# A vision layer with attention and a recurrence: the output projection with the roles of its two operands exchanged, the biases in one row, and a new order of loads and steps

## What was changed

The projection takes the output weights as the stationary operand, in two halves of 128 output columns, and the attention result as the moving one (as many columns as the group has rows). The result then lies with features on partitions; ScalarE copies it to `projected` in float32, and a new step `lay` transposes it back on TensorE, from where VectorE adds it to `hown`. The biases of the gates, the projection and the last layer are one row (`rowb`), loaded by two transfers; the last one is added by a matmul against ones instead of by VectorE. The token bias has a transfer and a semaphore of its own. The order of loads and of the steps on all four engines is another one.

```diff
-LOADS = ("x0 tok0 tok1 x1 small x2 v0 v1 x3 q0 q1 x4 k0 own0 k1 x5 own1 x6 own2 out0 out1 x7 own3 ffn0 ffn1 "
-         "x8 own4 rec0 rec1 x9 own5 ") + " ".join(f"x{p} own{p - 4}" for p in range(10, PAIRS)) + " own28 own29 own30 own31"
+LOADS = ("x0 tok0 tok1 x1 x2 x3 tokb x4 v0 v1 own0 own1 q0 own2 x5 q1 small k0 k1 x6 x7 out0 out1 own3 own4 ffn0 x8 "
...
             def small():
-                for t, b in ((tokb, tok_b), (ffnbo, ffn_bo)):
-                    sp.dma_start(t[:], b.partition_broadcast(P)).then_inc(ld_small, 16)
                 sp.dma_start(c0[:], in_c).then_inc(ld_small, 16)
+                sp.wait_ge(zeroed, 1)
                 for row in (0, LOW_ROW):
-                    sp.dma_start(gateb_f[row:row + 1, 0:GATES], gate_b).then_inc(ld_small, 16)
-                    sp.dma_start(gateb_f[row:row + 1, GATES:GATES + DIM], out_b).then_inc(ld_small, 16)
+                    sp.dma_start(rowb_f[row:row + 1, :], row_b).then_inc(ld_small, 16)
...
+                elif load == "tokb":
+                    sp.dma_start(tokb[:], tok_b.partition_broadcast(P)).then_inc(ld_tokb, 16)
...
-            def project(r, n):
-                o = wide(("project", r))[own(r), 0:DIM]
-                if n == 0:
+            def project(r, d):
+                n = ROWS[r]
+                if d == 0:
...
-                    pe.matmul(o, ones[:, 0:ROWS[r]], gateb[:, GATES:GATES + DIM], start=True, stop=False)
-                for j in range(HP // PROJECTS * n, HP // PROJECTS * (n + 1)):
-                    last = mm3(o, part(att, lambda t: t[:, r % 2, j, 0:ROWS[r]]), part(outw, lambda t: t[:, j, :]),
+                o = wide(("project", r))[:, d * P:d * P + n]
+                pe.matmul(o, rowb[:, GATES + d * P:GATES + (d + 1) * P], ones[:, 0:n], start=True, stop=False)
+                for j in range(HP):
+                    last = mm3(o, part(outw, lambda t: t[:, j, d * P:(d + 1) * P]), part(att, lambda t: t[:, r % 2, j, 0:n]),
                                False, j == HP - 1)
...
+            def lay(r):
+                pe.wait_ge(project_read, r + 1)
+                take("lay", r)
+                for k in range(KD):
+                    last = pe.transpose(p_z[:, k * P:(k + 1) * P], projected[:, k, :], ident[:])
+                last.then_inc(laid, 1)
...
             def outx(n):
...
+                o = wide(("outx", n))[:, 0:DIM]
+                pe.matmul(o, ones[:], rowb[:, GATES + DIM:BIASES], start=True, stop=False)
...
+            def project(r):
+                act.wait_ge(project_done, r + 1)
+                if r > 0:
+                    act.wait_ge(laid, r)
+                act.activation(projected[:, :, own(r)],
+                               wide(("project", r))[:, 0:DIM].rearrange("p (k t) -> p k t", k=KD)[:, :, 0:ROWS[r]], ACT.Copy,
+                               scale=1 / (SW * SA)).then_inc(project_read, 1)
...
             def embed(p):
                 if p == 0:
-                    dve.wait_ge(ld_small, 16 * 7)
+                    dve.wait_ge(ld_tokb, 16)
...
-                dve.wait_ge(project_done, r + 1)
-                dve.scalar_tensor_tensor(out=h, in0=wide(("project", r))[own(r), 0:DIM], scalar=1 / (SW * SA), in1=h,
-                                         op0=ALU.mult, op1=ALU.add).then_inc(project_read, 1)
+                dve.wait_ge(laid, r + 1)
+                dve.tensor_tensor(h, p_z[own(r), :], h, ALU.add).then_inc(laid_read, 1)
...
             def prepare():
-
+                dve.wait_ge(ld_small, 16 * 3)
...
-                for row in (0, LOW_ROW):
-                    for cut, factor in cuts:
-                        hi = dve.tensor_scalar(gateb[row:row + 1, cut], gateb_f[row:row + 1, cut], factor, None, ALU.mult)
+                for cut, factor in BIAS_CUTS:
+                    hi = dve.tensor_scalar(rowb[0:LOW_ROW + 1, cut], rowb_f[:, cut], factor, None, ALU.mult)
```

More of the change, by code:

```diff
@@ L54 @@
                     for r in range(NR) for p in range(0, ROW_GROUPS[r], GATE_PAIRS))
+BIASES = GATES + 2 * DIM
+BIAS_CUTS = ((slice(0, DIM), 2 * SW), (slice(DIM, GATES), SW), (slice(GATES, GATES + DIM), SW * SA),
+             (slice(GATES + DIM, BIASES), SW))
 GT = 2 * OWN * GATE_PAIRS
@@ L58 @@
 LEAD = 8
-EMBEDS, QUERIES, PROJECTS, SPLITS = 3, 2, 4, 3
+EMBEDS, QUERIES, PROJECTS, SPLITS = 3, 2, 2, 3
 DIRECT = 44
@@ L253 @@
 SCHEDULE = {engine: steps_in(text) for engine, text in ORDER.items()}
-BANKS = {"turn": "t", "turn_own": "t", "turnp": "t", "score": "a", "attend": "a", "query": "w", "fold": "w",
+BANKS = {"turn": "t", "turn_own": "t", "turnp": "t", "lay": "t", "score": "a", "attend": "a", "query": "w", "fold": "w",
          "project": "w", "outx": "w", "state_out": "w"}
@@ L288, in build_program @@
     tok_b = arg("in_tok_b", (DIM,))
-    out_b = arg("in_out_b", (1, DIM))
-    ffn_bo = arg("in_ffn_bo", (DIM,))
-    gate_b = arg("in_gate_b", (1, GATES))
+    row_b = arg("in_row_b", (1, BIASES))
     in_c = arg("in_c", (P, KD))
@@ L315, in build_program @@
         recw = halves("recw", [P, KD, 4 * DIM])
-        gateb = sb("gateb", [P, GATES + DIM], F16)
+        rowb = sb("rowb", [P, BIASES], F16)
         stage = sb("stage", [P, SB, 4 * DIM])
-        gateb_f = sb("gateb_f", [LOW_ROW + 1, GATES + DIM])
-        tokb, ffnbo = (sb(n, [P, DIM]) for n in ("tokb", "ffnbo"))
+        rowb_f = sb("rowb_f", [LOW_ROW + 1, BIASES])
+        tokb = sb("tokb", [P, DIM])
         c0 = sb("c0", [P, KD])
@@ L369, in build_program @@
         xo = sb("xo", [P, TILES, DIM])
+        projected = sb("projected", [P, KD, P])
         z2 = sb("z2", [P, DIM])
@@ L394, in build_program @@
         ld_w = [sem(f"ld_w{n}") for n in range(SB)]
-        ld_small = sem("ld_small")
+        ld_tokb, ld_small = sem("ld_tokb"), sem("ld_small")
         ld_x = [sem(f"ld_x{n}") for n in range(XB)]
@@ L410, in build_program @@
         fold_done, fold_hi, fold_lo = sem("fold_done"), sem("fold_hi"), sem("fold_lo")
-        project_done, project_read = sem("project_done"), sem("project_read")
+        project_done, project_read, laid, laid_read = (sem(n) for n in ("project_done", "project_read", "laid", "laid_read"))
         outx_done, outx_read, last_done = sem("outx_done"), sem("outx_read"), sem("last_done")
@@ L428, in read_out @@
                     "fold": (fold_lo, KD * 2 * n + step[-1] + 1 if kind == "fold" else 0),
-                    "project": (project_read, n + 1), "outx": (outx_read, n + 1)}[kind]
+                    "project": (project_read, n + 1), "lay": (laid_read, n + 1), "outx": (outx_read, n + 1)}[kind]
         def wide(step):
@@ L674, in project @@
                     take("project", r)
-                    pe.matmul(o, ones[:, 0:ROWS[r]], gateb[:, GATES:GATES + DIM], start=True, stop=False)
-                for j in range(HP // PROJECTS * n, HP // PROJECTS * (n + 1)):
-                    last = mm3(o, part(att, lambda t: t[:, r % 2, j, 0:ROWS[r]]), part(outw, lambda t: t[:, j, :]),
+                o = wide(("project", r))[:, d * P:d * P + n]
+                pe.matmul(o, rowb[:, GATES + d * P:GATES + (d + 1) * P], ones[:, 0:n], start=True, stop=False)
+                for j in range(HP):
+                    last = mm3(o, part(outw, lambda t: t[:, j, d * P:(d + 1) * P]), part(att, lambda t: t[:, r % 2, j, 0:n]),
                                False, j == HP - 1)
-                if n == PROJECTS - 1:
+                if d == KD - 1:
                     last.then_inc(project_done, 1)
+            def lay(r):
[4 more added lines that the diff above has]
+                last.then_inc(laid, 1)
             def turn_own(r):
@@ L706, in gates @@
                     o = p_gates[:, m * GS:m * GS + n]
-                    pe.matmul(o, gateb[:, cut], ones[:, 0:n], start=m == 0, stop=False, skip_group_check=True)
+                    pe.matmul(o, rowb[:, cut], ones[:, 0:n], start=m == 0, stop=False, skip_group_check=True)
                     for k in range(KD):
@@ L714, in outx @@
                 take("outx", n)
+                o = wide(("outx", n))[:, 0:DIM]
+                pe.matmul(o, ones[:], rowb[:, GATES + DIM:BIASES], start=True, stop=False)
                 for k in range(KD):
-                    last = mm3(wide(("outx", n))[:, 0:DIM], part(z2t, lambda t: t[:, n, k, :]),
-                               part(ffnw, lambda t: t[:, k, GATES:GATES + DIM]), k == 0, k == KD - 1)
+                    last = mm3(o, part(z2t, lambda t: t[:, n, k, :]), part(ffnw, lambda t: t[:, k, GATES:GATES + DIM]),
+                               False, k == KD - 1)
                 last.then_inc(outx_done, 1)
@@ L763, in _ @@
             parts = {"embed": embed, "turn": turn, "values": values, "query": query, "fold": fold, "score": score,
-                     "turnp": turnp, "attend": attend, "project": project, "turn_own": turn_own, "gates": gates, "outx": outx,
+                     "turnp": turnp, "attend": attend, "project": project, "lay": lay, "turn_own": turn_own, "gates": gates, "outx": outx,
```

(35 more changed lines are left out.)

## What the kernel has to compute

```python
h = patches(x) @ W_tok.T + b_tok                     # (64 images, 64 tokens, 256)
z = layernorm(h)
q, k, v = split(z @ W_qkv.T)                         # 16 heads of 64
dots = q @ k.T * 256 ** -0.5                         # only the top 6 of 64 per row are kept
out = softmax(top6(dots)) @ relu(v)
h = h + out @ W_out.T + b_out                        # the output projection
z = layernorm(h)
for t in range(64):                                  # a recurrence over the images
    f, i = sigmoid(z[t] @ wf.T + c @ uf.T + bf), sigmoid(z[t] @ wi.T + c @ ui.T + bi)
    c = f * c + i * tanh(z[t] @ wc.T + c @ uc.T + bc)
h = h + tanh(z @ wo.T + c @ uo.T + bo)               # c is the last state
```

## Where the time went without the edit

| | before |
|---|---|
| time, median of 3 (us) | 371.23 (370.47 to 371.67) |
| profiled execution (us) | 371.6 |
| its span, slowest of 8 cores (us) | 370.0 (cores: 366.6 to 370.0) |
| TensorE matmuls busy (us, share) | 326.6 (88%), 5376 instructions |
| VectorE busy | 260.5 (70%), 915 |
| ScalarE busy | 205.2 (55%), 512 |
| GpSimd busy | 143.6 (39%), 346 |
| read from HBM (MB) | 19.93 |

### One profiled run, no edit

One profiled execution on the slowest core, in us unless ns is written; L12 is line 12 of the kernel. 1 busy time (PEld: TensorE's weight loads), 2 busy tenths in 40 slices (PEclk: granted clock), 3 DMA queues, 4 the chain that ended last, 5 costly groups with the idle time before them and its releaser, 6 DMA issues.

```text
span 370.0 us, 15505 instructions; the slowest of 8 cores (366.6 to 370.0 us)
## 1 busy us (share of the span) xinstructions
PE 326.6 (88%) x5376; PEld 253.2 (68%) x5376; DVE 260.5 (70%) x915; ACT 205.2 (55%) x512; POOL 143.6 (39%) x346
## 2 busy tenths in 40 slices
PE   0648898799999999999999999999999999999762
PEld 0425676378897778775688876687867777778651
DVE  3245689998689777968567999757887867664433
ACT  4135779768577556657665777546454555422101
POOL 2244433996444634255642168312132012301001
PEclk9976999899999999999999999999999999999765
DMA  7697652113111111111211011000000000000001
GB/s 178 163 357 217 185 182 89 45 49 90 49 45 49 47 47 48 46 49 46 91 46 47 4 51 46 5 3 5 4 4 3 4 4 4 4 3 4 3 2 58
DMA packets 8739, 21.97 MB, mean 59 GB/s; under 512 B 1492, under 2 KB 2774, under 8 KB 8664
## 3 DMA queue, kind: packets, MB, share of 16 engines
q1 hardware_dynamic: 8664, 20.99, 18.9%
HBM read 19.93 MB, written 0.52 MB: 55 GB/s over the span
## 4 chain that ended last, share of the span: by engine, by line
PE 64%; DVE 11%; issue 9%; ACT 6%; POOL 3%; DMA 3%; SPq 1%; DVEq 1%; POOLq 0%; ACTq 0%
PE p_gates L728 6%; PE p_v L561 5%; PE p_wide L561 5%; PE p_gates L745 5%; PE p_v L563 5%; PE p_v L562 5%; PE p_wide L563 4%; PE p_wide L562 4%; PE p_embed L561 3%; PE p_embed L562 3%; PE p_embed L563 3%; DMA xf<-in_x 3%; PE p_attn L561 3%; PE p_attn L562 2%; PE p_attn L563 2%
## 5 line engine op out<-in xcount | busy, mean ns | idle before, releaser
L491 POOL TENSOR_TENSOR xs_lo<-xf,xs_hi 128x256 f16<-128x256 f32 x96 | 64.5, 694 | 38.2 <-ACT xs_hi L801 38.2
L561 PE MATMUL p_embed<-tokw_hi,xs_hi 128*128 128x256 f16 x168 | 47.3, 282 | 14.6 <-DVE tokw_lo L899 9.2
L818 ACT ACTIVATE vn_hi<-p_v 128x512 f16<-128x512 f32 x64 | 38.2, 596 | 26.0 <-PE p_v L563 24.9
L899 DVE SCALAR_TENSOR_TENSOR vn_lo<-p_v,vn_hi 128x512 f16<-128x512 f32 x64 | 43.8, 686 | 9.3 <-ACT vn_hi L818 8.7
L561 PE MATMUL p_v<-vw_hi,zt_hi 128*128 128x512 f16 x128 | 49.4, 386 | 0.3 <-DVE vn_lo L899 0.3
L562 PE MATMUL p_v<-vw_lo,zt_hi 128*128 128x512 f16 x128 | 49.3, 385 | 0.0
L563 PE MATMUL p_v<-vw_hi,zt_lo 128*128 128x512 f16 x128 | 49.0, 383 | 0.0
L562 PE MATMUL p_embed<-tokw_lo,xs_hi 128*128 128x256 f16 x168 | 47.5, 282 | 0.0
L563 PE MATMUL p_embed<-tokw_hi,xs_lo 128*128 128x256 f16 x168 | 47.4, 282 | 0.0
L728 PEld LDWEIGHTS p_gates<-state_halves,recw_lo 128*128 128x128 f16 x768 | 31.3, 96 | 13.5 <-issue 10.3
L728 PE MATMUL p_gates<-state_halves,recw_lo 128*128 128x8 f16 x768 | 34.2, 167 | 5.1 <-DVE state_halves L1062 5.1
(11 more groups left out here) (151 smaller groups left out, 1081.0 us busy)
## 6 DMA issues: line engine op xcount, KB each, us to landing
xf<-in_x SPq DMA_DIRECT2D x32, 384.0 KB, 3.4
stage<-in_v_w SPq DMA_DIRECT2D x2, 512.0 KB, 12.7
stage<-in_q_w SPq DMA_DIRECT2D x2, 512.0 KB, 10.7
stage<-in_k_w SPq DMA_DIRECT2D x2, 512.0 KB, 11.0
hown<-h SPq DMA_DIRECT2D x64, 8.0 KB
stage<-in_out_w SPq DMA_DIRECT2D x2, 512.0 KB, 9.5
stage<-in_ffn_w SPq DMA_DIRECT2D x2, 512.0 KB, 6.3
stage<-in_rec_w SPq DMA_DIRECT2D x2, 512.0 KB, 4.5
```

Of the source, the lines that this page charges most:

```text
L491: pool.tensor_tensor(xs[1][:, p % XS, cut], xf[:, p % XB, cut], xs[0][:, p % XS, cut], ALU.subtract).then_inc(x_lo, 1)
L561: pe.matmul(o, sh, mh, start=start, stop=False, skip_group_check=skip)
L818: act.activation(vn[0][:, p % VB, 512 * hf:512 * hf + 512], p_v[hf][:, :], ACT.Relu).then_inc(v_hi[hf], 1)
L899: return dve.scalar_tensor_tensor(out=o, in0=src, scalar=scale, in1=hi, op0=op, op1=ALU.subtract)
```

## A guess before measuring

The prediction took TensorE to bound the kernel from 90 to 340 us where the change acts. It summed 4.3 + 3 + 1, some 8 us, to 363.0 us, with a range of 356.0 to 369.0 us.

## Timing with the edit

Change in run time: -4.3%.

The changed kernel takes 355.28 us (354.94 to 355.54) where the kernel before takes 370.88: a ratio of 0.9574, 95% interval 0.9549 to 0.9599, some 15.6 us less. The profiled execution of after has a span of 353.4 us, that of before 370.0.

The account below looks back on a forecast made before the run.

Parts of the forecast that it names:

- both main terms: Net TensorE saving from the new projection, 4.3 us in the sum, and the gain at the start, 3 us.
- The saving in the projection: Output projection on TensorE: 48 matmuls of 64 columns replace 24 of 256 per group, about 8.9 us less.
- The price of the transposes: Two float32 transposes in each of eight groups on TensorE, 0.26 us each, cost 4.2 us.
- bias matmuls of the last layer: Bias in the last layer's four products on TensorE, counted as a cost of about 0.4 us.
- That this saving shows in the time because TensorE is the limit: From 90 to 340 us TensorE is busy nearly always, so 4 to 4.5 us less work there shortens the time.
- The gain at the start: Third pair issued right behind the second, so TensorE's early pause shrinks; only 3 us counted.
- The pause ahead of the third pair: At the start TensorE stood 4.6 us for the third pair, whose transfer came behind seven small ones.
- the cap: At the start, later value weights and transfers at about 190 GB/s limit the gain to 3 us.
- The clock: After the early pause TensorE ran at a clock of 0.68 and 0.81 until 40 us; no separate term.
- 1 us on VectorE for the bias row: VectorE, nearly full from 60 to 90 us, makes the bias row with fewer instructions: about 1 us saved.
- The tail: Final recurrence steps and last projection: about 1 us more for ScalarE and a transpose, yet counted as zero.
- The way to a slower time: Recurrence begins three pairs later; if the middle then waits, its 64 steps end late, about 374 us; slower 0.09.

## Afterwards

### Why the prediction was wrong: both main terms were too small

The measured time is 355.3 us; the forecast was 363.0 with a range from 356 to 369, and a sum of 4.3 us on TensorE, 3 us at the start and 1 us on VectorE. The main cause of the gain is two things. One is TensorE's cheaper output projection, in step lists that cover its longer round trip: with the old projection alone put back the changed kernel took 366.2 us, 10.9 more. The other is a start in which patches are loaded and embedded ahead of weights: with the old order of the first loads and steps put back, up to the first projection, the cores whose clock was not lowered (mean 0.95) had a median span of 357.9 us, 6.5 more than such cores of the changed kernel (351.4; before, 367.6). The prediction had 4.3 and 3 us for the two.

- **The saving in the projection, forecast at 8.9 us: right, a little small.** Matmuls of 64 columns cost 0.03 us from start to start, those of 256 columns 0.11 us. The distances between starts in the projection add up to 22.8 us before and 12.2 us after, 10.6 us less. Most of what the forecast missed is a cost it did not look for: wherever a matmul with 64 or 32 stationary columns stands ahead of one with 128, seventeen times in the old projection and never in the new one, the distance is 0.205 us and not 0.109, 1.6 us in all.
- **The price of the transposes, forecast at 4.2 us: the first mis-sized term.** I took 0.26 us for one from a row of the chain of waits, for a single transpose. Two in a row took 0.25 us together; the sixteen cost about 2.3 us. So the net saving of the projection on TensorE was about 8.3 us, not the 4.7 that was left of it (4.3 with the bias matmuls of the last layer).
- **That this saving shows in the time because TensorE is the limit: too simple.** In the changed lists it shows in full and more, 10.9 us. With the new projection alone in the old lists the kernel took 380.6 us, 9.5 more than before, though TensorE had some 8 us less to do. The result now goes from TensorE to ScalarE, back to TensorE, to VectorE, GpSimd and VectorE, and back to TensorE. The lists of after put 54.6 us of TensorE work into that chain over the eight groups and leave 8.0 us unused in it; with the new projection in the old lists it was 42.6 us, and TensorE left 22.2 us unused there. The Trainium skill, page "TensorE: Matmul & The Clock Gate", section "Architectural detail: the array is 16× 32×32, not 1× 128×128", calls ScalarE's and VectorE's queues strict first-in first-out; the trace agrees, as VectorE added the laid rows at 318.73 us, only behind other steps of its list, and TensorE waited 2.22 us for it.
- **The gain at the start, forecast at 3 us: the second mis-sized term, and the largest miss of a single one.** TensorE's unused time by 40 us (the time gone by, less what its matmuls until then cost at full clock) fell from 25.6 to 17.2 us, 8.4 us, of which 6.5 are left at the end by the spans above. The pause ahead of the third pair, which I put down to the small loads, is a small part of it: with the changed kernel's four small transfers put ahead of that pair again, it took 356.4 us, 1.1 more. The three small transfers that the change saves may be worth more: the third pair, issued at 6.2 us, was ready at 15.3 to 16.8 us over the cores behind seven of them and at 11.4 to 14.7 behind four, with the same weights behind it. The step that failed is the cap: I held the gain down with the rate of the transfers, about 190 GB/s, but the same bytes at the same rate keep TensorE busy or not by their order. A pair of images is 384 KB and gives TensorE 1.95 us of work by itself, the value weights are two transfers of 512 KB and give none until pairs are embedded. With the changed kernel's lists and weights first TensorE paused for 3.1 and 4.0 us, the mean clock from 30 to 40 us was 0.80, and the kernel took 363.6 us; with patches first it paused for 1.3 and 1.9 us, kept 1.00 up to 40 us, and took 356.4. Some 2 us of these 7.2 are lists that do not fit the loads, as the old lists with the old loads, at the median span of 357.9 us, were 2.3 us quicker than the new lists with them (360.2).
- **The clock** was in my text (0.68 and 0.81), but not in my sum. The kernel before has 3.4 to 10.2 us at half clock (1.2 of 2.4 GHz) between 19 and 35 us on every core, the changed one 3.4 us on one core of eight. The Trainium skill, the same page, section "HAM oscillation — how this bites in real kernels", says that a long wait of TensorE for data is followed by work at the cold clock; the traces agree: behind the wait of 4.63 us in the kernel before, matmuls of 256 columns stand 0.21 us apart where they stood 0.11 us apart ahead of it. How much of the gain is the clock and how much the pauses themselves is not separated.
- **1 us on VectorE for the bias row: not shown.** The instructions that make the bias row take 5.6 us where they took 6.0, and no run singles them out.
- **The tail, counted as zero: right within about 1 us.** The unused time behind 300 us went from 20.2 to 19.5 us, and all behind 90 us from 32.8 to 31.5. The clock there was lower, not higher: behind 300 us the changed kernel has 25.6 to 31.3 us at half clock on its eight cores, the one before 15.4 to 22.6.
- **The way to a slower time, a recurrence that begins three pairs later:** it did not come. Its first step stood at 102.7 us before and at 102.8 after, since the first 90 us went faster. But the danger was real: with the new list up to the first gates and the old one behind, the kernel took 376.8 us.

The parts don't add up freely. The old projection put back costs 10.9 us and the old start 6.5, together 17.4 and so more than the 15.6 us gained; and the new lists, loads and bias row with the old projection gain 4.7 us by themselves (366.2), while the new projection in the old lists loses 9.5. What stays open is whether the old kernel could gain as much with a list searched for the old projection and the new loads: the two joins of old and new lists that I tried lost the lead at or soon behind the join (371.4 and 376.8 us).

### What to carry to other kernels

Order the first loads by how soon each gives the limiting engine work, not by when the data is first named: the new order of first loads, with steps that fit it, was worth some 6.5 us of 370, through pauses not taken and the clock that they cost; with steps that did not fit them, the old loads cost 7.2. Before an exchange of matmul operands that adds a round trip over other engines, count the work that can stand between its ends in every engine's fixed list; some 8 us less TensorE work made the kernel 9.5 us slower until the lists covered the trip. And read the price of a short instruction from a run of several in a row, not from the distance behind a single one.

### What the runs showed of the hardware that was not expected

- A float32 transpose of 128x128 on TensorE costs 0.11 to 0.14 us from start to start at full clock where two stand in a row, though each lasts 0.27 to 0.31 us.
- A matmul of 256 moving columns with 64 or 32 stationary columns stands 0.205 us ahead of a next one with 128 stationary columns, and 0.109 us ahead of one like itself (kernel before, seventeen places).
- A transfer of 384 KB issued at 5.6 to 6.5 us was ready, by the start of its conversion, at 15.3 to 16.8 us over the eight cores when seven small transfers stood ahead of it, and at 11.4 to 14.7 us when four did, with two transfers of 512 KB right behind it both times. That the small ones are the cause is not shown, as other things of the two kernels differ too.
- Two of the kernels, the old one with its third pair early and the changed one with the old start, had a granted clock of 0.81 from some 32 to 193 us in their profiles, one on two cores and one on all eight, while the changed kernel had none in its profile. What sets it off was not tried.
